# Clearing PSUM banks with one-column products on TensorE instead of copies on ScalarE, with registers read 2 or 4 at a time

## The chip, the cores and the metric

The kernel runs on one core of a Trainium2 chip. The metric is the device time of one execution in microseconds. Engines: PE (TensorE), PEld (its weight load), DVE (VectorE), ACT (ScalarE), POOL (GpSimd), SP (SyncE). A "q" behind a name means the engine's instruction queue, whose sequencer handles waits and register instructions.

## What is computed

Two graph blocks over one graph of 3125 nodes and 50000 edges, sorted by destination; 256 features, float32.

```python
def _gcn_conv(x, src, dst, W, b, n):
    xw = x @ W
    deg = segment_sum(ones, dst) + 1.0
    dinv = rsqrt(deg)
    agg = segment_sum(xw[src] * (dinv[src] * dinv[dst])[:, None], dst)
    return agg + (dinv * dinv)[:, None] * xw + b

# block 0: three such layers, relu after the first two
x = _layernorm(x + L0(x))
# block 1: the 32 largest of each row of x @ W_neigh, averaged over the edges
x = _layernorm(x + x @ W_self + segment_sum(maxk(x @ W_neigh, 32)[src], dst) / max(deg, 1))
```

The destinations are drawn as `3125 * uniform ** 2`, so low-numbered nodes have many edges and high-numbered ones few.

## The kernel before

The kernel never gathers rows. It first builds the dense matrix AT of edge counts (source by destination, f16, in SBUF), and then all four segment sums are matrix products with it (L1086 and L1096 in the TensorE block, from about 243 us to the end). The change touches only the first part, here called the builder.

**Steps.** The destinations are cut into 158 windows of 20 nodes (WIN, NW), the edges into 391 groups of 128 (NG). As the edges are sorted, each window needs the groups that reach into it; going through windows and groups in order like a staircase gives NSTEP = 158 + 391 - 1 = 548 steps. Each step is one product of TensorE (L1057): weights are a one-hot block over a source node's place in its tile (`lohot`, 128 x 128), the moving operand is a one-hot block over (source tile, node in the window) (`keyhot`, 128 x 500), and the product is added to the PSUM bank of its window. Which bank (the window number modulo 8) depends on the data: it is read from the table `bank_at` into a register, LOADS = 32 registers at a time (L1049), and the product's address is computed from it.

**VectorE** makes `keyhot` for every step (L748) and `lohot` for every eight (L745), in the function `hots`. `keyhot` is a ring of 8 (RING), so VectorE waits until step s - 8 has been counted (semaphore `s_cnt`).

**ScalarE** takes the windows in pairs (79 of them). For pair j it waits until its last step is counted (the count comes from the table `ends_at`, read at L580), copies the two banks into AT (L586, signals `s_done`), and then, but for the last four pairs, writes zeros over both banks (L591, signals `s_free` by 2). After pairs 37, 56, 68 and 78 (`last_of`) it issues three DMAs each that move rows of column sums (L597).

**SyncE** holds the gates. A gate is a group of 4 steps (GATE). From the table `gate_at` (read at L393) SyncE knows how many banks must have been freed before gate g, waits for that on `s_free` (L399), and raises `s_go`, on which TensorE waits before the gate's first step. The first eight banks are cleared ahead of the loop by eight one-column products with `start=True` into column 511 of each bank, which no step writes (L1044): the steps add with `start=False`, and after a product with `start=True` in a bank, the first addition to each other column overwrites what was there.

**Tables.** VectorE computes `bank_at`, `ends_at` and `gate_at` from the steps' places in PSUM (L754 to L771) before the loop; `nb` holds -512 times the window of each step. After the builder, TensorE sums degrees (L1065), VectorE adds the self loops (L784), ScalarE and VectorE split x (L607, L793), and L1086 starts.

Of the kernel before, what the change touches and what calls it, by code (L numbers as in the profile page):

```python
# [23 lines left out]
F32 = mybir.dt.float32  # L24
F16 = mybir.dt.float16
I32 = mybir.dt.int32
ACT = mybir.ActivationFunctionType
# [11 lines left out]
NW = 2 * -(-N // (2 * WIN))  # L39
# [7 lines left out]
NSTEP = NW + NG - 1  # L47
PIECES = 3
PS = 4 * -(-NSTEP // (4 * PIECES))
NS = PIECES * PS  # L50
BANKS = 8
# [1 line left out]
LOS = 8  # L53
LORING = 2
GATE = 4
LOADS = 32
NOWHERE = 32000
ROUND = 1.5 * 2 ** 23
BANK = 512

TURN = 1.5 * 2 ** 23 * BANK * BANKS


CT = 4
# [53 lines left out]
def gnn(nc, x, src, dst, w1, b1, w2, b2, w3, b3, wself, wneigh, out):  # L118
    def sb(name, shape, dt):
        return nc.alloc_sbuf_tensor(name, shape, dt).ap()  # L120

    def sem(name):
        return nc.alloc_semaphore(name)
# [9 lines left out]
    XS0 = 2 * 14 * D  # L133
    SX = sb("SX", [128, XS0 + (NT + XA) * 2 * D], F16)
# [12 lines left out]
    ident16 = sb("ident16", [128, TR], F16)  # L147
    minus16 = sb("minus16", [128, TR], F16)
    one16 = sb("one16", [128, 32], F16)
    zero32 = sb("zero32", [128, 1], F32)  # L150
    tabs = sb("tabs", [128, 8, NT], F32)
    deg, dinv, sdeg, rdeg, rneigh = (tabs[0:TR, i, :] for i in range(5))
    rdeg1 = tabs[0:TR, 6, :]
# [22 lines left out]
    KEYS = NT * WIN  # L176
# [4 lines left out]
    iota_key = S.bitcast(F16)[:, o:o + KEYS]  # L181
# [8 lines left out]
    NGATE = NS // GATE  # L190
    ends0 = -(-NGATE // 4) * 4
    gate_at = DG[0:1, 0:NGATE].bitcast(I32)
    ends_at = DG[0:1, ends0:ends0 + NW // 2].bitcast(I32)


    o = 0
# [14 lines left out]
    tmpk = scratch(NS)  # L211
    iota512, nb, fl = scratch(NS), scratch(NS), scratch(NS)
# [7 lines left out]
    P = nc.alloc_psum_tensor("P", [128, BANKS, BANK], F32).ap()  # L220
    Pf = P.rearrange("p b c -> p (b c)")
# [10 lines left out]
    s_dc = sem("dve_constants_ready")  # L232
# [5 lines left out]
    s_tab = sem("step_tables_ready")  # L238
# [1 line left out]
    s_los = sem("step_lo_one_hots_ready")  # L240
    s_go = sem("steps_may_go")
    s_cnt = sem("step_counted")
    s_free = sem("window_banks_free")
    s_done = sem("window_pair_evacuated")
    s_diag = sem("identities_ready")
    s_loops = sem("self_loops_added")
# [108 lines left out]
    with nc.Block() as block:  # L355

        @block.sync
        def _(sp):
# [11 lines left out]
            last = dst[0:(NG - 1) * GE].rearrange("(g e) -> g e", e=GE)[:, GE - 1:GE]  # L370
# [19 lines left out]
            gate = sp.alloc_register("gate")  # L390
            for j0 in range(0, NGATE, LOADS):
                n = min(LOADS, NGATE - j0)
                _, free = nc.values_load_multi_w_load_instructions(  # L393
                    gate_at[0:1, j0:j0 + n], engines=[mybir.EngineType.SP], min_val=1, max_val=NW,
                    skip_runtime_bounds_check_because="windows are numbered from 0 to NW - 1")
                for j in range(n):
                    sp.reg_alu(gate, sp.to_reg(free[j]), 1, ALU.max)
                    sp.wait_ge(s_free, gate)
                    sp.sem_inc(s_go, 1)  # L399

            sp.wait_ge(s_cnt, NSTEP)
# [164 lines left out]
        def _(act):  # L566
# [6 lines left out]
            PAIRS_W = NW // 2  # L573
# [3 lines left out]
            for j in range(PAIRS_W):  # L577
                if j % LOADS == 0:
                    n = min(LOADS, PAIRS_W - j)
                    _, ends = nc.values_load_multi_w_load_instructions(  # L580
                        ends_at[0:1, j:j + n], engines=[mybir.EngineType.Activation], min_val=1,
                        max_val=NSTEP, skip_runtime_bounds_check_because="counts of steps, at least one")
                b = 2 * j % BANKS
                act.reg_alu(count, act.to_reg(ends[j % LOADS]), 1, ALU.max)
                act.wait_ge(s_cnt, count)
                act.activation(ATt[:, :, 2 * WIN * j:2 * WIN * (j + 1)].rearrange("p t (b c) -> p b t c", b=2),  # L586
                               P[:, b:b + 2, 0:KEYS].rearrange("p b (t c) -> p b t c", c=WIN), ACT.Copy
                               ).then_inc(s_done, 1)
                if j < PAIRS_W - BANKS // 2:
                    act.wait_ge(s_done, j + 1)  # L590
                    act.activation(P[:, b:b + 2, 0:KEYS], zero32[:, :].unsqueeze(2).broadcast_to([128, 2, KEYS]),  # L591
                                   ACT.Copy).then_inc(s_free, 2)
                if j in last_of:
                    i = last_of.index(j)
                    act.wait_ge(s_done, j + 1)
                    for c in range(3):
                        act.dma_start(sums[c * NT:(c + 1) * NT, TR * SUMS[i]:TR * SUMS[i + 1]],  # L597
                                      ATt[TR + c:TR + c + 1, :, TR * SUMS[i]:TR * SUMS[i + 1]]
                                      ).then_inc(s_sums[i], 16)
# [81 lines left out]
        def _(dve):  # L681
# [11 lines left out]
            link(dve.memset(lastd, 0))  # L693
            dve.sem_inc(s_dc, 1)
            dve.memset(mhalf, -0.5)
            dve.memset(one16[:, :], 1.0)
            dve.memset(zero32[:, :], 0.0).then_inc(s_dc, 1)

            dve.wait_ge(s_edges, 16 * 6)
            dve.wait_ge(s_prev, 16 * GK)  # L700
# [5 lines left out]
            for a, b, size in scaled:  # L706
                last = dve.tensor_scalar(a, b, (size - 1) / 2, 1.0 / size, ALU.subtract, ALU.mult)
            link(last)
            for a, b, size in scaled:
                last = dve.tensor_scalar(a, a, ROUND, ROUND, ALU.add, ALU.subtract)  # L710
# [13 lines left out]
            for p in range(PIECES):  # L724
                ks = groups_of(p)
                for k in ks:
                    dve.tensor_scalar(ended[:, k, piece(p)], iota_s[:, piece(p)], gend[:, k:k + 1], None, ALU.is_gt)
                    last = dve.tensor_scalar(started[:, k, piece(p)], iota_s[:, piece(p)], gprev[:, k:k + 1], None,
                                             ALU.is_gt)
# [22 lines left out]
            for p in range(PIECES):  # L752
# [10 lines left out]
                if p < PIECES - 1:  # L763
                    for s in range(p * RING // 2, (p + 1) * RING // 2):
# [1 line left out]
            dve.wait_ge(s_places, PIECES + 1)  # L766
            dve.scalar_tensor_tensor(ends_at[0:1, :], P[0:1, EB, 1:NW:2], 1.0, iota_s[0:1, 1:NW:2], ALU.add, ALU.add)

            dve.tensor_scalar(gate_at[0:1, 0:NGATE - 1], nb[0:1, GATE - 1:NS - GATE:GATE], -1.0 / BANK, 1.0,
                              ALU.mult, ALU.add)  # L770
            dve.tensor_scalar(gate_at[0:1, NGATE - 1:NGATE], nb[0:1, NSTEP - 1:NSTEP], -1.0 / BANK, 1.0,  # L771
                              ALU.mult, ALU.add).then_inc(s_tab, 1)
            for s in range(RING, NSTEP):
                hots(s)

# [1 line left out]
            dve.wait_ge(s_dcol, 1)  # L777
            a = SUMS[3]
            dve.tensor_scalar(deg[:, 0:a], P[0:TR, DB, 0:a], 1.0, None, ALU.add).then_inc(s_degc, 1)
            dve.wait_ge(s_done, NW // 2)  # L780
            dve.wait_ge(s_diag, 1)
            step = AC + TR
            d = AT[0:TR, 0:(NT - 1) * step].rearrange("p (t c) -> p t c", c=step)[:, :, 0:TR]
# [230 lines left out]
        def _(pe):  # L1014
# [27 lines left out]
            pe.wait_ge(s_tlo, PIECES)  # L1042
            for b in range(BANKS):
                last = pe.matmul(P[:, b, BANK - 1:BANK], q16[:, 0, 0, :], q16[:, 0, 0, 0:1], start=True, stop=True)  # L1044
            last.then_inc(s_free, BANKS)
            for s in range(NSTEP):
                if s % LOADS == 0:
                    n = min(LOADS, NSTEP - s)
                    _, bank = nc.values_load_multi_w_load_instructions(  # L1049
                        bank_at[0:1, s:s + n], engines=[mybir.EngineType.PE], min_val=0, max_val=BANK * (BANKS - 1),  # L1050
                        skip_runtime_bounds_check_because="banks are numbered modulo BANKS")
                if s % GATE == 0:
                    pe.wait_ge(s_go, s // GATE + 1)
                pe.wait_ge(s_hots, s + 1)
                if s % LOS == 0:
                    pe.wait_ge(s_los, s // LOS + 1)
                pe.matmul(Pf[:, bass.ds(bank[s % LOADS], KEYS)], lohot[:, s // LOS % LORING, :, s % LOS], keyhot[:, s % RING, :],  # L1057
                          start=False, stop=True, skip_group_check=True).then_inc(s_cnt, 1)


            pe.wait_ge(s_done, (NW - BANKS) // 2 + 1)
            for a, b in zip(SUMS, SUMS[1:]):
                pe.wait_ge(s_sums[SUMS.index(a)], 16 * 3)
                for t in range(a, b):
# [221 lines left out]
```

## Time and profile before

| | |
|---|---|
| Median of 3 runs | 898.95 us (898.33 to 900.18) |
| Profiled execution | 896.05 us |
| Its span, first to last instruction | 894.2 us |
| Mean granted TensorE clock | 0.966 |
| Busy: PE / DVE / ACT | 806.3 / 456.6 / 215.5 us |
| First and last product of the steps | 26.4 / 236.4 us |

The span is that of the instructions of the core; the execution's own time is 1.85 us more. Times in the rows are microseconds from the start of the span, unless marked ns. A granted clock of 1.0 is 2.4 GHz and 0.5 is 1.2 GHz; a number between them is a mean over both. An instruction's recorded duration on TensorE includes the time in its pipeline, so starts that follow one another, and not durations, tell its rate.

### The profile page before, as it was taken

What the parts mean: (1) busy time and instruction counts of PE and PEld (TensorE: products, weight loads), DVE (VectorE), ACT (ScalarE), POOL (GpSimd) and SP (SyncE); (2) the same over time, 40 slices, a digit from 0 to 9 for tenths busy, and PEclk for the clock granted to TensorE, in tenths of its full rate; (3) what the DMA queues carried; (4) which work ended last, traced back from release to release, by engine and by line L of the source; (5) the groups of instructions that cost most, each with busy time, mean ns of one, the idle gap of its engine ahead of it and who ended that gap; (6) DMA issues with size and microseconds to landing.
All of it is one profiled execution on the core that took longest, in us unless ns stands there. A gap on an engine that the chain in (4) does not pass through costs nothing.

```text
span 894.2 us, 15674 instructions
## 1 busy us (share of the span) xinstructions
PE 806.3 (90%) x5180; PEld 560.5 (63%) x5180; DVE 456.6 (51%) x1445; ACT 215.5 (24%) x315; POOL 65.4 (7%) x103
## 2 busy tenths in 40 slices
PE   3777778676599999999999999999999999999996
PEld 1344444332346455555645555998899989999996
DVE  7899999887663212121411122147668767333222
ACT  1036787988830011010100000001111111100000
POOL 2000000000200000000000000021332221111000
PEclk9999898987799999999999999999999999999999
DMA  7100000000100000023000003302122143123110
GB/s 173 43 1 0 1 1 5 7 6 2 29 0 24 6 24 24 23 63 81 25 6 24 23 23 86 88 7 70 36 70 65 33 112 103 41 53 96 45 45 23
DMA packets 38030, 35.45 MB, mean 40 GB/s; under 512 B 3856, under 2 KB 37900, under 8 KB 37975
## 3 DMA queue, kind: packets, MB, share of 16 engines
q1 hardware_dynamic: 37615, 34.25, 14.8%
q10 hardware_dynamic: 360, 0.47, 0.4%
q8 instruction: 34, 0.56, 0.3%
q14 instruction: 21, 0.17, 0.1%
HBM read 19.77 MB, written 14.46 MB: 38 GB/s over the span
## 4 chain that ended last, share of the span: by engine, by line
PE 69%; DVE 15%; issue 6%; ACT 6%; DMA 1%; ACTq 1%; POOL 1%; SPq 1%; DVEq 0%; POOLq 0%
PE P L1086 30%; PE P L1096 25%; DVE SX L748 8%; ACT AT L586 5%; PE P L1057 4%; PE P L1158 4%; PE P L1208 3%; DVE lohot L745 2%; PE P L1141 2%; ACT P L591 1%; ACTq L597 1%; PE P L1196 1%; DVE SX L920 1%; DVE SX L991 1%; DVE B L985 1%
## 5 line engine op out<-in xcount | busy, mean ns | idle before, releaser
L1096 PE MATMUL P<-SX,AT 125*125 125x256 f16 x2500 | 278.7, 273 | 1.1 <-DVE SX L920 1.1
L1096 PEld LDWEIGHTS P<-SX,AT 125*125 (+1 forms) x2500 | 274.0, 137 | 2.7 <-issue 1.4
L1086 PE MATMUL P<-AT,SX 125*128 (+2 forms) x1400 | 271.3, 353 | 0.0
L1086 PEld LDWEIGHTS P<-AT,SX 125*128 125x128 f16 x1400 | 128.1, 97 | 136.1 <-issue 1.9
L1057 PE MATMUL P<-SX,lohot 128*128 128x500 f16 x548 | 158.3, 440 | 54.4 <-DVE SX L748 26.8
L1057 PEld LDWEIGHTS P<-SX,lohot 128*128 128x128 f16 x548 | 80.0, 148 | 132.3 <-issue 109.3
L748 DVE TENSOR_SCALAR SX<-SX 128x500 f16<-128x500 f16 x548 | 151.8, 345 | 3.0 <-PE P L1057 0.8
L586 ACT ACTIVATE AT<-P 128x1000 f16<-128x1000 f32 x79 | 78.1, 993 | 63.0 <-PE P L1057 62.9
L852 DVE SCALAR_TENSOR_TENSOR SX<-P,tabs,SX 125x256 f16<-125x256 f32 (+1 forms) x50 | 20.9, 477 | 129.4 <-ACT SX L623 129.4
L623 ACT ACTIVATE SX<-P,tabs 125x256 f16<-125x256 f32 (+1 forms) x50 | 19.8, 474 | 242.1 <-PE P L1158 242.1
L591 ACT ACTIVATE P<-zero 128x1000 f32<-128x1000 f32 x75 | 75.5, 1007 | 6.9
L920 DVE SCALAR_TENSOR_TENSOR SX<-P,tabs,SX 125x256 f32<-125x256 f32 x50 | 21.8, 476 | 84.6 <-PE P L1096 76.4
L745 DVE TENSOR_TENSOR lohot<-SX 128x1000 f16<-128x1000 f16 x69 | 46.6, 676 | 20.7 <-PE P L1057 20.3
L862 DVE TENSOR_SCALAR SX<-P 128x1000 f16<-128x1000 f32 (+1 forms) x14 | 15.2, 1088 | 68.8 <-PE P L1086 42.1
L985 DVE MAX8 B<-SX 125x8 f32<-125x256 f32 x100 | 37.4, 414 | 9.6 <-ACT SX L649 9.3
L541 POOL TENSOR_TENSOR SX<-SX,B 125x1024 f32<-125x1024 f32 (+1 forms) x7 | 14.8, 2113 | 354.5 <-DMA SX<-in_x 354.5
L991 DVE MATCH_REPLACE8 SX<-B,SX 125x256 f32<-125x256 f32 x100 | 40.2, 408 | 0.0
L1208 PE MATMUL P<-W,DG 128*125 128x512 f16 x150 | 34.6, 379 | 1.0 <-DVE DG L961 1.0
L871 DVE TENSOR_TENSOR SX<-P,SX 128x1000 f16<-128x1000 f32 (+1 forms) x7 | 7.6, 1087 | 50.6 <-ACT SX L614 50.6
L664 ACT ACTIVATE SX<-SX 125x256 f16<-125x256 f32 (+1 forms) x25 | 9.6, 417 | 83.9 <-DVE SX L995 83.8
L914 DVE TENSOR_SCALAR SX<-SX,mv,rstd 125x256 f32<-125x256 f32 x50 | 18.7, 414 | 18.6 <-POOL rstd L535 18.6
L1208 PEld LDWEIGHTS P<-W,DG 128*125 128x125 f16 x150 | 20.0, 136 | 11.1 <-DVE DG L961 1.2
(116 smaller groups left out, 362.7 us busy)
## 6 DMA issues: line engine op xcount, KB each, us to landing
SX<-xparts SPq DMA_DIRECT2D x15, 448.0 KB
SX<-in_x SPq DMA_DIRECT2D x12, 448.0 KB
xparts<-SX SPq DMA_DIRECT2D x10, 448.0 KB
base<-SX SPq DMA_DIRECT2D x25, 112.0 KB
SX<-base SPq DMA_DIRECT2D x6, 448.0 KB
out<-SX SPq DMA_DIRECT2D x12, 224.0 KB
xparts<-SX SPq DMA_DIRECT2D x23, 112.0 KB
SX<-xparts SPq DMA_DIRECT2D x15, 52.0 KB
```

Of the source, the lines that this page charges most:

```text
L586: act.activation(ATt[:, :, 2 * WIN * j:2 * WIN * (j + 1)].rearrange("p t (b c) -> p b t c", b=2), P[:, b:b + 2, 0:KEYS].rearrange("p b (t ...
L591: act.activation(P[:, b:b + 2, 0:KEYS], zero32[:, :].unsqueeze(2).broadcast_to([128, 2, KEYS]), ACT.Copy).then_inc(s_free, 2)
L745: dve.tensor_tensor(lohot[:, s // LOS % LORING, 0:TR, :], iota_lo, steplo[:, s:s + LOS].unsqueeze(1).broadcast_to([128, TR, LOS]), ALU.is_ ...
L748: dve.tensor_scalar(keyhot[:, s % RING, :], iota_key, stepkey[:, s:s + 1], None, ALU.is_equal).then_inc(s_hots, 1)
L920: last = dve.scalar_tensor_tensor(ring_tile(k, j), P[0:TR, bank + j // 2, (j % 2) * D:(j % 2 + 1) * D], scale[:, bass.ds(t0 + j, 1)], ring ...
L985: dve.max(top8[0:TR, v, r, :], row).then_inc(s_topk, 1)
L991: dve.match_replace(neigh_left[v], top8[0:TR, v, r, :], row, GONE).then_inc(s_topk, 1)
L1057: pe.matmul(Pf[:, bass.ds(bank[s % LOADS], KEYS)], lohot[:, s // LOS % LORING, :, s % LOS], keyhot[:, s % RING, :], start=False, stop=True ...
L1086: last = pe.matmul(P[:, 2 * (k % 2) + h, 0:nt * TR], lhs, rhs, start=first and u == 0 and a == 0, stop=final and u == n - 1 and a == 1)
L1096: last = pe.matmul(P[0:TR, bank + j // 2, (j % 2) * D:(j % 2 + 1) * D], lhs, rhs, start=first and u == 0 and a == 0 and j % 2 == 0, stop=f ...
L1158: last = pe.matmul(P[0:TR, 6 + j // 2, (j % 2) * D:(j % 2 + 1) * D], hT[:, a, kt, j * TR:(j + 1) * TR], w, start=kt == 0 and (a, b) == PRO ...
L1208: last = pe.matmul(P[0:TR, 6 + slot2(k, j), :], x1T[:, slot2(k, j), a, h, :], W4p[h][b], start=h == 0 and (a, b) == PRODUCTS[0], stop=h == ...
```

## The change

TensorE takes over the clearing. At each gate from step 8 on, it reads two registers (`clear_at`) with the banks of the next two pairs of windows after the pair in which the previous step lies, waits for its gate, and issues four products of one column with `start=True` into column 511 of these banks, at register addresses. ScalarE's zero copies (L591) and the semaphore `s_free` go. `s_done` now starts at FREE = 4 and counts evacuated pairs; the gate waits on it until the pair two before that of the previous step is evacuated. VectorE's tables change: `gate_at` is computed from the previous gate's last step, and `clear_at` is new. All reads of registers in the builder (TensorE's banks, SyncE's gates, ScalarE's ends) are of 4 registers instead of 32.

```diff
-LOADS = 32
+LOADS = 4
+FREE = BANKS // 2
+TWO = 1.5 * 2 ** 23 * BANK * 2
@@ tables
-    zero32 = sb("zero32", [128, 1], F32)
+    clear_at = SX[0:1, XS0:XS0 + 4 * 2 * NGATE].bitcast(I32).rearrange("p (g c) -> p g c", c=4)
@@ SyncE
-                    sp.wait_ge(s_free, gate)
+                    sp.wait_ge(s_done, gate)
@@ ScalarE, after the evacuation of pair j
-                if j < PAIRS_W - BANKS // 2:
-                    act.wait_ge(s_done, j + 1)
-                    act.activation(P[:, b:b + 2, 0:KEYS], zero32[:, :].unsqueeze(2).broadcast_to([128, 2, KEYS]),
-                                   ACT.Copy).then_inc(s_free, 2)
                 if j in last_of:
-                    act.wait_ge(s_done, j + 1)
+                    act.wait_ge(s_done, FREE + j + 1)
@@ VectorE
-            dve.memset(zero32[:, :], 0.0).then_inc(s_dc, 1)
-            dve.tensor_scalar(gate_at[0:1, 0:NGATE - 1], nb[0:1, GATE - 1:NS - GATE:GATE], -1.0 / BANK, 1.0,
-                              ALU.mult, ALU.add)
-            dve.tensor_scalar(gate_at[0:1, NGATE - 1:NGATE], nb[0:1, NSTEP - 1:NSTEP], -1.0 / BANK, 1.0,
-                              ALU.mult, ALU.add).then_inc(s_tab, 1)
+            pair = nb[0:1, GATE - 1:NS - GATE:GATE]
+            near, turns = (tmpk[0:1, 0:3 * NGATE].rearrange("p (q g) -> p q g", g=NGATE),
+                           iota512[0:1, 0:2 * NGATE].rearrange("p (q g) -> p q g", g=NGATE))
+            link(dve.tensor_scalar(near[:, 2, 1:], pair, BANK / 2, TWO, ALU.add, ALU.add))
+            for q in range(2):
+                last = dve.tensor_scalar(near[:, q, 1:], near[:, 2, 1:], TWO, 2.0 * BANK * (q + 1), ALU.subtract,
+                                         ALU.subtract)
+            link(last)
+            link(dve.tensor_scalar(turns[:, :, 1:], near[:, 0:2, 1:], BANK * (BANKS - 2) / 2, TURN, ALU.add, ALU.add))
+            dve.memset(gate_at[:, 0:1], FREE)
+            dve.tensor_scalar(gate_at[:, 1:], near[:, 0, 1:], -0.5 / BANK, FREE - 2.0, ALU.mult, ALU.add)
+            dve.scalar_tensor_tensor(clear_at[:, 1:, 0:2].rearrange("p g q -> p q g"), turns[:, :, 1:], TURN,
+                                     near[:, 0:2, 1:], ALU.subtract, ALU.subtract).then_inc(s_tab, 1)
@@ TensorE
-            last.then_inc(s_free, BANKS)
+            last.then_inc(s_done, FREE)
                 if s % GATE == 0:
+                    if s >= BANKS:
+                        _, ahead = nc.values_load_multi_w_load_instructions(
+                            clear_at[0:1, s // GATE, 0:2], engines=[mybir.EngineType.PE], min_val=0,
+                            max_val=BANK * (BANKS - 2),
+                            skip_runtime_bounds_check_because="pairs are numbered modulo BANKS // 2")
                     pe.wait_ge(s_go, s // GATE + 1)
+                    if s >= BANKS:
+                        for q in range(2):
+                            for b in range(2):
+                                pe.matmul(Pf[:, bass.ds(ahead[q] + (b * BANK + BANK - 1), 1)], iota_key[:, 0:128],
+                                          iota_key[:, 0:1], start=True, stop=True, skip_group_check=True)
```

## Rows read from the trace of the kernel before

**Rows 1.** The page: its chain that ended last, and one of its groups.

```profile
PE P L1086 30%; PE P L1096 25%; DVE SX L748 8%; ACT AT L586 5%; PE P L1057 4%; PE P L1158 4%; PE P L1208 3%; DVE lohot L745 2%; PE P L1141 2%; ACT P L591 1%; ACTq L597 1%; PE P L1196 1%; DVE SX L920 1%; DVE SX L991 1%; DVE B L985 1%
...
L591 ACT ACTIVATE P<-zero 128x1000 f32<-128x1000 f32 x75 | 75.5, 1007 | 6.9
```

**Rows 2.** Stretches: busy time of PE, PEld, DVE, ACT, POOL; granted clock, DMA.

```profile
24.00:138.00 114.00, 88.42 (x326) 46.88 (x322) 106.70 (x352) 61.22 (x62) 0.00 (x0) 0.93 0.02 6
...
176.00:216.00 40.00, 26.91 (x91) 12.90 (x91) 32.35 (x105) 36.23 (x38) 0.00 (x0) 0.87 0.03 4
216.00:230.00 14.00, 10.92 (x27) 3.97 (x26) 9.63 (x28) 11.64 (x13) 0.00 (x0) 0.51 0.04 5
```

**Rows 3.** Line L1057, from 20 to 140 us and from 140 to 240.

```profile
L1057 PE MATMUL P<-SX,lohot x320: 372/377/633, 26.4 to 137.8; 128*128 128x500 f16 x160
...
L1057 PE MATMUL P<-SX,lohot x228: 372/377/639, 140.2 to 236.4; 128*128 128x500 f16 x114
```

**Rows 4.** Timeline of VectorE; start, duration, then the instructions.

```profile
79.40 2.16 DVE L748 TENSOR_SCALAR SX<-SX 128x500 f16<-128x500 f16 x8
...
82.07 2.16 DVE L748 TENSOR_SCALAR SX<-SX 128x500 f16<-128x500 f16 x8
```

**Rows 5.** Chain that ended last, in order of time: start, us, what.

```profile
154.54 1.90 ACTq L597
...
160.62 1.00 ACT AT L586
...
162.64 1.00 ACT AT L586
```

**Rows 6.** Waits from 24 to 240 us, of VectorE and of SyncE's queue.

```profile
DVE lohot L745 <- PE P L1057: 20.3, 23, 3.3
...
SPq L399 <- ACT P L591: 185.6, 73, 16.1
```

**Rows 7.** Register reads: two of L1049, then L393; ns min/median/max, first and last start.

```profile
L1049 PEldq TENSOR_LOAD <-bank_at x1: 335/335/335, 234.1 to 234.1; - x1
...
L1049 PEldq TENSOR_LOAD <-bank_at x1: 2132/2132/2132, 137.8 to 137.8; - x1
...
L393 SPq TENSOR_LOAD <-DG x3: 1865/1867/1877, 57.9 to 162.8; - x3
...
L393 SPq TENSOR_LOAD <-DG x1: 961/961/961, 217.6 to 217.6; - x1
```

**Rows 8.** Sequencer instructions of L1057 and L1054 in the burst at 140 us.

```profile
L1057 PEldq FUSED_REGOPS  x8: 37/37/37, 140.1 to 141.0; - x8
...
L1054 PEldq EVENT_SEMAPHORE  x1: 51/51/51, 140.6 to 140.6; - x1
```

**Rows 9.** Timeline from 18 to 34 us: weight loads of single steps.

```profile
27.62 0.17 PEld L1057 LDWEIGHTS P<-SX,lohot 128*128 128x128 f16 x1 [0.25 <-issue]
...
28.04 0.17 PEld L1057 LDWEIGHTS P<-SX,lohot 128*128 128x128 f16 x1 [0.25 <-issue]
...
31.79 2.11 PEld L1057 LDWEIGHTS P<-SX,lohot 128*128 128x128 f16 x10 [0.25 <-issue]
```

**Rows 10.** Timeline at 23.7 us: the eight products of L1044.

```profile
23.76 0.37 PE L1044 MATMUL P<-AT 128*128 128x1 f16 x8 [4.35 <-DVE DG L771]
```

**Rows 11.** Chain that ended last, from the tables to the first step.

```profile
23.45 0.20 DVE DG L769
...
23.73 2.06 SPq L393
...
25.93 0.02 SPq L399
...
26.06 0.02 SPq L399
...
26.36 3.98 PE P L1057 x9
```

**Rows 12.** Timeline at the end of the builder.

```profile
235.50 3.67 ACT L586 ACTIVATE AT<-P 128x1000 f16<-128x1000 f32 x4
```

More of the change, by code:

```diff
@@ L242, in gnn @@
     s_cnt = sem("step_counted")
-    s_free = sem("window_banks_free")
     s_done = sem("window_pair_evacuated")
@@ L695, in _ @@
             dve.memset(mhalf, -0.5)
-            dve.memset(one16[:, :], 1.0)
-            dve.memset(zero32[:, :], 0.0).then_inc(s_dc, 1)
+            dve.memset(one16[:, :], 1.0).then_inc(s_dc, 1)
             dve.wait_ge(s_edges, 16 * 6)
@@ L779, in _ @@
             dve.tensor_scalar(deg[:, 0:a], P[0:TR, DB, 0:a], 1.0, None, ALU.add).then_inc(s_degc, 1)
-            dve.wait_ge(s_done, NW // 2)
+            dve.wait_ge(s_done, FREE + NW // 2)
             dve.wait_ge(s_diag, 1)
@@ L1058, in _ @@
                           start=False, stop=True, skip_group_check=True).then_inc(s_cnt, 1)
-            pe.wait_ge(s_done, (NW - BANKS) // 2 + 1)
+            pe.wait_ge(s_done, FREE + (NW - BANKS) // 2 + 1)
             for a, b in zip(SUMS, SUMS[1:]):
```

## The prediction

> **What bounds the kernel now.** I read the page's share lines first, then the chain that ended last, then a table of stretches, then single lines inside the stretch that the change touches. TensorE is busy in nearly every stretch of the page, but that is an average: the change lies wholly in the first 240 us, where the matrix of edge counts is built in 548 steps (L1057), and there TensorE is not the limit. Of the whole chain the builder takes only DVE L748 8%, ACT L586 5%, L1057 4%, L745 2% and L591 1% [rows 1]; from 243 us on, the two product loops L1086 and L1096 carry it, and nothing of the change touches them.
>
> The builder has two regimes. From 24 to 138 us, 320 steps are done; VectorE is busy 106.7 of 114 us and ScalarE 61.2 [rows 2, 3]. VectorE makes one block of right-hand one-hots per step and one block of left ones per eight; eight steps start every 2.67 us (79.40, 82.07) [rows 4], 0.333 us per step or 1.33 us per gate of four. From 138 to 236 us the other 228 steps are done [rows 3], 0.42 us each, and ScalarE is busy 36.2 of 40 us in the stretch 176 to 216 [rows 2]. The chain there alternates evacuation, clear, evacuation: 160.62, 162.64, one pair of windows every 2.02 us [rows 5], of which 1.00 us is the evacuation [rows 5] and 1.01 us the clear [rows 1]. The clears also reach the rest of the chain through SP, whose gate wait at L399 is released by L591 [rows 6].
>
> The windows are drawn from the data. Counting from the formula of the reference, the 79 pairs of windows take 47, 20, 17, 13 steps at the start and 4 to 6 each in the second half. At 5 steps a pair VectorE would need 5 x 0.333 = 1.67 us where ScalarE takes 2.02. So about 0.35 us per pair for some 46 pairs, 16 us, plus the catching up after ScalarE's DMA issues, is what the clears cost. With no clears and no new cost VectorE alone would set the pace: 67.5 groups of eight after 27.0 us, 67.5 x 2.67 = 180 us, last step at about 207.5 us instead of 236.4 [rows 3], 29 us less.
>
> **What is removed.** 75 clears of 1.01 us [rows 1] leave ScalarE, which keeps 79 evacuations and is then far from any limit. The zero constant goes too, worth nothing. The long register reads go: on TensorE's queue one read of 32 registers takes 2.13 us [rows 7], seventeen times in 548 steps, and meanwhile the queue feeds nothing. In the first regime these are covered: VectorE runs up to eight steps ahead of TensorE (a ring of eight), and all its waits for TensorE at L745 come to 20.3 us over the whole builder [rows 6].
>
> **What is added to TensorE's queue.** This is the term that I think decides. Everything that uses a register passes through TensorE's sequencer. In an undisturbed burst with the one-hots ready, eight address computations (FUSED_REGOPS) of L1057 start between 140.1 and 141.0 us, with one plain wait (L1054) among them [rows 8]: 0.9 us for seven intervals and a wait. I take 0.115 us for each product with a register address, and 0.105 us for a separate wait. The recorded ends are rounded to 0.1 us, so the product can cost 0.10 to 0.13. The array itself needs less: at full clock ten steps' weight loads take 2.11 us, (2.11 - 0.14) / 9 = 0.22 us from one to the next [rows 9], and a one-column product starts 0.03 us after the last (eight in 0.37 us, the last of them 0.165 long) [rows 10].
>
> Per gate of four steps, from step 8 on, TensorE's sequencer then does:
> - one read of four bank registers. The trace has exactly one such read, at 234.1 us: 0.335 us [rows 7]. To the next instruction 0.06 us (the read at 137.8 ends at 139.93, and the first address computation follows at 140.1 with a separate wait between) [rows 7, 8]. Together 0.395.
> - one read of two clear registers. Not in the trace. Between 4 and 32 registers the slope is (2.131 - 0.335) / 28 = 0.064 us a register, which gives 0.335 - 2 x 0.064 = 0.207; the other bound is that it costs as much as four, 0.335. I take 0.207, as the slope is large beside what is left over at zero registers, plus 0.06: 0.267.
> - four one-column products with register addresses, 4 x 0.115 = 0.46. Lower bound 4 x 0.03 = 0.12, if the sequencer passed them as fast as those with fixed addresses.
> - four steps, 4 x 0.115 = 0.46, and a separate wait in every second gate (two semaphores before the step), 0.05.
> Sum 0.395 + 0.267 + 0.46 + 0.51 = 1.63 us per gate, 0.41 us per step. Against that stand 1.33 us of VectorE and 4 x 0.22 + 4 x 0.03 = 1.0 us of the array. The sequencer becomes the bound, in both regimes: slower than the 0.35 us per step of the first (320 steps in 111 us), and about equal to the 0.42 of the second. Today the same accounting gives, for 32 steps, 2.13 + 0.06 + 8 x (0.105 + 0.46) = 6.7 us against VectorE's 10.7, which is why the long reads hide.
>
> The Trainium skill, "DMA: Bandwidth & Descriptors", section on latency and other measured facts, gives a register read a floor of about 600 ns. The one row of four registers shows 335 ns on TensorE's queue, so the trace does not agree. By the skill's figure the gate would cost (0.60 - 0.335) + (0.60 - 0.207) = 0.66 us more, an estimate of +89 us.
>
> **What moves elsewhere.** SyncE reads its gates four at a time: ten registers took 0.961 and 32 took 1.867 us [rows 7], slope 0.041, so four take about 0.71; with four gates of 0.13 us (25.93, 26.06) [rows 11] that is 1.3 us per 6.5 us, hidden under TensorE's sequencer. ScalarE reads four counts every four pairs, hidden now that it idles half its time. Its twelve DMA issues (L597, three after each of pairs 37, 56, 68 and 78) are dear, the third of the first group alone 1.90 us [rows 5], the group about 3; a pair now has about 1 us of slack, so a delay is made good in three pairs.
>
> The gate also becomes stricter: before a gate after a step in pair p, pair p-2 must be evacuated, where before it was the pair four earlier than the gate's last step that had to be evacuated and cleared. Behind this wait stand the clears and all four steps, and then VectorE's ring. Counted over the step list, the last step of pair p-2 lies at least 6 steps before the gate (twice 6, seven times 7, otherwise 8 and more). Six steps are 6 x 0.41 = 2.4 us; the release needs 0.38 (product) + 1.0 (evacuation) + 0.1 + 0.43 (from SyncE's wait at 25.93 to the first step at 26.36) [rows 3, 5, 11] = 1.9. It is covered; at VectorE's pace it would just be (2.0).
>
> At the start, VectorE makes the tables by seven small dependent operations where it had two, and one such operation holds the chain for about 0.2 us, with a wait behind it for about 0.3 [rows 11]: about +1.4 us. Against that SyncE's first read shrinks from 2.06 us to about 0.8. First step at 26.6 instead of 26.36.
>
> **The sum.** First step 26.6; rest of gate 0 0.46; gate 1 0.96; 135 gates x 1.63 = 220.2; less one dispatch 0.1: last step starts at 248.1 us, before 236.4 [rows 3], +11.7. Behind the last step ScalarE had four evacuations queued up (235.50 to 239.17) [rows 12], 2.7 us after the last step's start; with a free ScalarE it is two, 2.2 us: -0.5. From there to the end all is as before, shifted. +11.2 us: 896.05 + 11.2 = 907.3 for the profiled execution. That execution lies 2.9 us below the median of 898.95, so a median of 910.2; I say 910.
>
> Its own range: the second read at 0.335 instead of 0.207, +17; a dispatch at 0.10 to 0.13 over eight per gate, -16 to +16. 894 to 928.
>
> **The clock.** The granted clock is 0.93 from 24 to 138 us, 0.87 later, 0.51 from 216 to 230 [rows 2] (0.87 holds for 176 to 216), so it changes between 2.4 and 1.2 GHz. At 1.2 GHz a step takes 0.42 us (27.62, 28.04) [rows 9], a gate 4 x 0.42 + 4 x 0.05 = 1.88 us, more than the sequencer's 1.63. An isolated slow stretch is absorbed by products queued ahead; a lasting one is not.
>
> **Rivals.**
> - Dispatch is cheap (10%): the clears pass at the array's 0.03 us. Gate 1.63 - 0.34 = 1.29, below VectorE's 1.33, VectorE bounds: last step about 207.5 instead of 236.4, tail as above, 898.95 - 29 = 870. For it: the eight fixed one-column products; against: the clears have register addresses, and those of L1057 show 0.115. This is the rival of the other sign, and it decides at 1.55 us per gate (-0.08 x 137 = -11). The Trainium skill, "TensorE: Matmul & The Clock Gate", Part 1, states that starts of small products never come closer than about 25 ns; by that rule, read as the whole price of a clear, the time is this rival's, and the trace agrees for fixed addresses (0.03).
> - Half of that (9%): clears at 0.06 to 0.08, -19 to -30 on the sum but never below VectorE: 880 to 893.
> - TensorE's array in the slow clock throughout (7%): the share of a gate that the array works at full clock is 1.0 / 1.63 = 61%, between the 0.22 / 0.333 = 66% of the first regime (granted 0.93) and the 5 x 0.22 / 2.02 = 54% of the second (0.87), which speaks against it; the stretch 216 to 230 at 0.51 [rows 2] speaks for it. Then 137 x (1.88 - 1.63) = +34: 944.
> - Short reads have SyncE's price, 0.71 and 0.63 us (4%): +0.80 per gate, +108: 1018.
> - The stricter gate waits (6%): 0.5 us at perhaps 20 of the close gates, +10: 920.
> - The forecast itself: 64%.
>
> **How the numbers follow.** Below 882 lie the cheap dispatch and a little of the half case (11%), above 932 the slow clock and the dear reads with a tail (10%): range 882 to 932. Within 0.2% (1.8 us, about what this measurement can tell from none) lies a strip of the forecast's lower end, 5%; faster 22% (10 + 9 + 3 of the forecast's lower end); slower 73%.
>
> **What would show it.** L591 gone and ScalarE's busy time down by 75 us. If I am right, starts of the steps come at 1.6 us per gate evenly from 27 to 248 us, VectorE waits for TensorE in every group of eight, SyncE waits for ScalarE hardly at all, and reads at TensorE's queue last about 0.33 and 0.21 us, 272 of them. Step wrong: read durations near 0.2 and 0.1, or address computations closer than 0.1 us at the clears; then VectorE is busy throughout at 2.67 us per eight.

## The result and the profile after

The changed kernel takes 967.9 us (966.22 to 969.49, 4 runs) against 898.64 us for the kernel before beside it: a ratio of 1.0767, 95% interval 1.0735 to 1.08, 69 us slower. The forecast had the direction and the bound that causes it, but only 11 of the 69 us; the time lies outside its range.

The page of the changed kernel: first its chain that ended last, by line, then three of its groups. L1075 is the product of a step (L1057 before), L1070 a clearing product, L746 and L743 VectorE's one-hots.

```profile
PE P L1104 27%; PE P L1114 24%; PE P L1075 17%; PE P L1070 6%; PE P L1176 3%; PE P L1226 3%; PE P L1159 2%; ACT AT L589 1%; POOL tabs L529 1%; PE P L1214 1%; DVE SX L998 1%; DVE SX L927 1%; DVE B L992 1%; DVE SX L746 0%; DVE stats L934 0%
...
L589 ACT ACTIVATE AT<-P 128x1000 f16<-128x1000 f32 x79 | 78.9, 1003 | 210.9 <-PE P L1075 210.9
...
L1070 PE MATMUL P<-SX 128*128 128x1 f16 x540 | 71.3, 176 | 37.2 <-issue 32.6
...
L743 DVE TENSOR_TENSOR lohot<-SX 128x1000 f16<-128x1000 f16 x69 | 46.9, 679 | 58.4 <-PE P L1075 58.4
```

Where VectorE and ScalarE carried the builder before [rows 1], TensorE's steps and clears now carry 23% of the chain and VectorE almost nothing. ScalarE has lost its 75 us of zeros and waits for TensorE 211 us; VectorE waits for it at every group of eight, 58 us in place of 20 [rows 6]. So neither of the two old limits is left. The stretches (busy time of PE, PEld, DVE, ACT, POOL, then the granted clock) show that the old two regimes have become one: VectorE is busy 71% in both.

```profile
24.00:100.00 76.00, 64.01 (x295) 34.43 (x296) 53.85 (x168) 8.03 (x8) 0.00 (x0) 0.89 0.04 9
200.00:260.00 60.00, 50.89 (x232) 27.54 (x232) 42.38 (x132) 21.76 (x23) 0.00 (x0) 0.86 0.05 6
```

The single lines of TensorE's queue in the whole kernel: the bank reads (L1056), the clear reads (L1061), the address computations of steps and clears, and the products. Columns as in [rows 7].

```profile
L1056 PEldq TENSOR_LOAD <-bank_at x137: 328/333/554, 25.2 to 304.7; - x137
...
L1061 PEldq TENSOR_LOAD <-SX x135: 535/537/811, 27.7 to 305.1; - x135
...
L1075 PEldq FUSED_REGOPS  x548: 37/37/42, 25.9 to 306.6; - x183
...
L1075 PE MATMUL P<-SX,lohot x548: 371/427/639, 26.0 to 307.1; 128*128 128x500 f16 x183
...
L1070 PEldq FUSED_REGOPS  x540: 46/48/51, 28.3 to 306.1; - x180
```

Here is the result in two numbers. The read of two registers lasts 0.537 us, more than the read of four at 0.333, and 135 gates from 27.7 to 305.1 us are (305.1 - 27.7) / 134 = 2.07 us each. The last step starts at 307.1 instead of 236.4 us [rows 3], 70.7 later; what follows the last step is 966.1 - 307.1 = 659.0 us against 894.2 - 236.4 = 657.8 before. All of the loss lies in the builder.

One gate in the timeline of the changed kernel shows what the array does meanwhile:

```profile
120.04 1.07 PE L1075 MATMUL P<-SX,lohot 128*128 128x500 f16 x4
...
121.55 0.55 PE L1070 MATMUL P<-SX 128*128 128x1 f16 x4 [0.44 <-issue]
122.04 0.64 PEld L1075 LDWEIGHTS P<-SX,lohot 128*128 128x128 f16 x4
```

The last of four steps ends at 121.1; then the array does nothing until 121.55, as the queue reads registers; then four clears, 0.125 us apart ((0.55 - 0.175) / 3); the next steps start at 122.04, 2.00 us after the first. "Issue" is the page's word for a wait on nothing that it can name; here it is the time that TensorE's own queue needs.

### The profile page after: what moved, and what is told of

Read it like the earlier page. It is cut to its first block, busy times and chain, and to the rows that moved or that the text cites. A ratio compares the mean times of both kernels' runs of the same rounds, so it can differ in the third digit from the quotient of the medians.

```text
span 966.1 us, 17382 instructions
## 1 busy us (share of the span) xinstructions
PE 891.0 (92%) x5720; PEld 610.7 (63%) x5720; DVE 471.5 (49%) x1449; ACT 144.2 (15%) x240; POOL 66.7 (7%) x103
## 4 chain that ended last, share of the span: by engine, by line
PE 85%; issue 6%; DVE 5%; ACT 1%; POOL 1%; ACTq 1%; SPq 0%; DVEq 0%; DMA 0%; POOLq 0%
PE P L1104 27%; PE P L1114 24%; PE P L1075 17%; PE P L1070 6%; PE P L1176 3%; PE P L1226 3%; PE P L1159 2%; ACT AT L589 1%; POOL tabs L529 1%; PE P L1214 1%; DVE SX L998 1%; DVE SX L927 1%; DVE B L992 1%; DVE SX L746 0%; DVE stats L934 0%
## 5 line engine op out<-in xcount | busy, mean ns | idle before, releaser
L1075 PE MATMUL P<-SX,lohot 128*128 128x500 f16 x548 | 180.7, 463 | 3.9 <-SPq L402 0.4
L746 DVE TENSOR_SCALAR SX<-SX 128x500 f16<-128x500 f16 x548 | 159.7, 346 | 22.9 <-PE P L1075 18.3
L1070 PEld LDWEIGHTS P<-SX 128*128 128x128 f16 x540 | 52.0, 99 | 113.4 <-issue 100.1
L1070 PE MATMUL P<-SX 128*128 128x1 f16 x540 | 71.3, 176 | 37.2 <-issue 32.6
L1075 PEld LDWEIGHTS P<-SX,lohot 128*128 128x128 f16 x548 | 77.7, 148 | 38.6 <-issue 19.6
L743 DVE TENSOR_TENSOR lohot<-SX 128x1000 f16<-128x1000 f16 x69 | 46.9, 679 | 58.4 <-PE P L1075 58.4
L529 POOL TENSOR_TENSOR tabs<-tabs 125x3 f32<-125x3 f32 (+1 forms) x3 | 6.5, 2190 | 302.5 <-DVE tabs L786 302.5
```

The lines of the kernel that those rows point to most:

```text
L743: dve.tensor_tensor(lohot[:, s // LOS % LORING, 0:TR, :], iota_lo, steplo[:, s:s + LOS].unsqueeze(1).broadcast_to([128, TR, LOS]), ALU.is_ ...
L746: dve.tensor_scalar(keyhot[:, s % RING, :], iota_key, stepkey[:, s:s + 1], None, ALU.is_equal).then_inc(s_hots, 1)
L1070: pe.matmul(Pf[:, bass.ds(ahead[q] + (b * BANK + BANK - 1), 1)], iota_key[:, 0:128], iota_key[:, 0:1], start=True, stop=True, skip_group_c ...
```

## The experiments

The theory after the result (Q): TensorE's queue bounds the builder. Each gate costs what its queue does, and a register read costs a fixed part, 0.27 us for each whole group of four registers, and 0.23 for each left over. For TensorE's 4, 2 and 32 registers this gives 0.34, 0.53 and 2.23 us; measured are 0.333, 0.537 and 2.132, so 0.26 for a four fits better. SyncE's reads have the same form with smaller sizes. Its 4 and 32 (0.296, and 1.867 in [rows 7]) give 0.07 fixed and 0.224 a four, its 2 (0.472) gives 0.20 a single. Its read of ten, two fours and two singles, then comes to 0.92 us; [rows 7] has 0.961. ScalarE's last read is one of three, 0.703 us where its fours take 0.310 (median): 0.21 a single. Reads of one register alone are in no run. SyncE's reads in the changed kernel, first one of four, then the last, of two, and ScalarE's last, of three:

```profile
L396 SPq TENSOR_LOAD <-DG x1: 296/296/296, 293.8 to 293.8; - x1
...
L396 SPq TENSOR_LOAD <-DG x1: 472/472/472, 302.0 to 302.0; - x1
...
L583 ACTq TENSOR_LOAD <-DG x1: 703/703/703, 302.8 to 302.8; - x1
```

Rivals: the array and its lower clock (C); the place of the new table (P); the stricter gate (G). Each experiment below was timed against the kernel before on the same chip (896.5 to 898.9 us). "Last step" is the start of the last product of the builder.

**1. Reading more registers to spend less time.**

```diff
-                            clear_at[0:1, s // GATE, 0:2], engines=[mybir.EngineType.PE], min_val=0,
+                            clear_at[0:1, s // GATE, 0:4], engines=[mybir.EngineType.PE], min_val=0,
```

The two added columns are zero and unused.

> The changed kernel, whose read of the two clear registers is widened to four (two of them unused). Theory Q (the sequencer of TensorE's queue bounds, and a register read costs about 0.07 us + 0.27 us for each whole group of four registers + 0.23 us for each register left over): the read falls from 0.54 to 0.33 us, 135 x 0.205 = 28 us less, 940 us, although more is read. Rival C (the array at the lower clock bounds): nothing changes, 966 to 970. Rival P (the read is dear because of where its table lies): the read stays at 0.54 or rises, 968 or more.

Measured: 944.9 us, ratio 1.0521 (1.0471 to 1.0572), 23 us below the change. The clear read of this kernel, and its steps:

```profile
L1062 PEldq TENSOR_LOAD <-SX x135: 327/328/333, 28.2 to 278.0; - x135
...
L1076 PE MATMUL P<-SX,lohot x548: 372/376/636, 26.5 to 279.8; 128*128 128x500 f16 x183
```

0.328 us from the same table in the same place: P falls. The last step starts at 279.8, 27.3 us earlier, as Q said. Some 5 us of these did not reach the end, because the part behind the builder was 664.0 us long here, against 659.0. In it TensorE waits once for 3.9 us for VectorE (L922 to L1215; the longest such wait of the changed kernel is 0.9), and the granted clock is 0.92 from 750 to 765 us. Why that wait came is not shown.

**2. One read of eight.** Banks and clear addresses of a gate lie side by side in one table with rows of eight (the lines that fill it, and the read of two that goes, are left out below).

```diff
-                if s % LOADS == 0:
-                    _, bank = nc.values_load_multi_w_load_instructions(bank_at[0:1, s:s + n], ...)
+                if s % GATE == 0:
+                    _, bank = nc.values_load_multi_w_load_instructions(tables[s // PS][0:1, s % PS // GATE, :], ...)
+                    ahead = bank[4:6]
```

> The changed kernel with the four bank registers and the two clear registers in one table, read together, eight registers a gate. Theory Q: 0.07 + 2 x 0.27 = 0.60 us and one gap of 0.06 in place of 0.33 + 0.54 and two gaps, 0.33 us less per gate, 135 x 0.33 = 45 us less, 923 us. Rival C: 966 to 970. Rival P (the table in SX is dear): the first 92 gates read eight from SX at over 0.8 us, gain under 15 us.

Measured: 928.6 us, 1.0329 (1.0277 to 1.0381). The reads from SX take

```profile
L1064 PEldq TENSOR_LOAD <-SX x92: 587/590/1137, 25.2 to 181.9; - x92
```

0.590 us for two whole fours. The last step starts at 262.9, 44.2 earlier; again the part behind is long (664.6, with one such wait of 3.5 us).

**3. The reads alone.** The kernel before with `LOADS = 4`; ScalarE clears as before.

```diff
-LOADS = 32
+LOADS = 4
```

> The kernel before with nothing changed but LOADS 32 to 4: ScalarE still clears. Theory Q: per gate 0.39 + 0.11 + 0.46 = 0.96 us of sequencer, below VectorE's 1.33, so it stays hidden; the seventeen idle stretches of 2.1 us on TensorE's queue go, VectorE's waits (20 us) shrink, and the builder ends 8 to 15 us earlier: 884 to 891 us. Rival C (many small reads break up TensorE's work, its granted clock falls and costs time): the clock in the builder falls below 0.9 and the time is 900 or more.

Measured: 886.45 us, 0.9882 (0.9832 to 0.9932), 1.2% faster than before. This half of the change is a gain, and it was there to be had alone. Its last step starts at 226.9, 9.5 earlier, and the granted clock from 24 to 75 us rose to 0.94 (0.91 before) and from 75 to 138 to 1.00 (0.94). Of the 9.5 us, 1.7 lie ahead of the first step, which starts at 24.7 instead of 26.4 us; SyncE's first read, 2.06 us long before [rows 11], is of four registers now. VectorE's waits for TensorE at `lohot` fall from 20.3 [rows 6] to 13.3 us.

**4. Bank reads of 32 in the changed kernel.**

```diff
+PLOADS = 32
-                if s % LOADS == 0:
-                    n = min(LOADS, NSTEP - s)
+                if s % PLOADS == 0:
+                    n = min(PLOADS, NSTEP - s)
```

> The changed kernel with TensorE's bank registers read 32 at a time again; clears, their reads and all else as changed. Theory Q: per 32 steps one read of 2.13 + 0.06 us in place of eight of 0.39: 0.94 us less, 17 x 0.94 = 16 us less, 952 us. Rival C: the idle stretches lower the clock further, so 968 or more.

Measured: 952.0 us, 1.0595 (1.054 to 1.0649), as Q said: where the queue bounds, one read of 32 (2.137 us here) beats eight of four. The small reads help only where the queue does not bound.

**5. No clears.** Here the banks are not cleared.

```diff
-                    if s >= BANKS:
-                        for q in range(2):
-                            for b in range(2):
-                                pe.matmul(Pf[:, bass.ds(ahead[q] + (b * BANK + BANK - 1), 1)], ...)
```

> The changed kernel with the four clearing products of each gate left out (banks are not cleared, so the counts are wrong); both register reads stay. Theory Q (TensorE's sequencer): a gate falls by 4 x 0.124 = 0.50 us from 2.02 to 1.52, still above VectorE's 1.33: 135 x 0.50 = 67 us less, with the array's waiting some 5 more: 895 to 901 us. Rival C (the array and its clock): four one-column products are 0.1 us of array work, 135 x 0.1 = 14 us less, 954. Rival G (the stricter gate is what costs): nothing changes.

Measured: 869.2 us, 0.9693 (0.9677 to 0.971), 30 us less than expected. The expectation was for another kernel than ran: with no use left for the two registers, their read had been dropped as well, and TensorE's queue has 137 reads of four and no others. It then needs 0.96 us a gate by the accounting of experiment 3, and VectorE bounds (busy 169.9 of 170 us):

```profile
30.00:200.00 170.00, 139.29 (x511) 71.50 (x510) 169.89 (x574) 70.66 (x71) 0.00 (x0) 1.00 0.02 3
```

So clears and their reads together cost the change at least 967.9 - 869.2 = 99 us, as VectorE stops the gain, and taking the zeros off ScalarE, with small reads, is worth 28 us as long as nothing has to be done in their place.

**6. One read of eight, no clears.** The same cut in the kernel of experiment 2; the banks are not cleared, and the read stays, as its first four registers are needed.

> The kernel with one read of eight registers a gate, and the clearing products left out as well (counts wrong). Theory Q: 0.59 + 0.06 + 0.05 + 0.48 = 1.18 us a gate, below VectorE's 1.33, so VectorE bounds: the builder ends some 25 us before that of the kernel before, 870 to 876 us. This is what free clears would be worth. Rival G (the stricter gate waits for the evacuation): 890 or more, with waits of TensorE for SyncE.

Measured: 873.6 us, 0.9742 (0.9717 to 0.9767). Against experiment 2 the four clears alone are worth 55 us, and would be worth more if VectorE did not stop the gain. VectorE bounds again (169.1 of 170 us), and the stricter gate, which both of these kernels keep, holds nothing up: TensorE waits for SyncE 1.9 us in all. G falls.

**7. Reads of two in the kernel before**, with ScalarE clearing.

```diff
+PLOADS = 2
-                if s % LOADS == 0:
-                    n = min(LOADS, NSTEP - s)
+                if s % PLOADS == 0:
+                    n = min(PLOADS, NSTEP - s)
```

> The kernel before with ScalarE's clears, SyncE and ScalarE reading four registers at a time, TensorE two at a time. Theory Q: two reads of 0.54 + 0.06 a gate and 0.57 for the steps, 1.76 us in place of 0.96, so the sequencer bounds in both regimes: the builder ends at about 267 us, 927 us, although each read asks for half of what the four-register one asks. If a read's price grew with its registers from 0.33 at four (the prediction's line, 0.21 for two), a gate would be 1.11 us and nothing would change: 886.

Measured: 932.3 us, 1.0391 (1.0373 to 1.0408). Against experiment 3 this is 46 us slower for reads of half the size:

```profile
L1050 PEldq TENSOR_LOAD <-bank_at x274: 530/533/1192, 24.2 to 268.6; - x137
```

The same 0.533 us from another table, without any clearing product. The price of a read of two belongs to the count, not to the table or to the clears.

**8. The stricter gate alone**, in the kernel of experiment 3.

```diff
-            dve.tensor_scalar(gate_at[0:1, 0:NGATE - 1], nb[0:1, GATE - 1:NS - GATE:GATE], -1.0 / BANK, 1.0,
-                              ALU.mult, ALU.add)
-            dve.tensor_scalar(gate_at[0:1, NGATE - 1:NGATE], nb[0:1, NSTEP - 1:NSTEP], -1.0 / BANK, 1.0,
-                              ALU.mult, ALU.add).then_inc(s_tab, 1)
+            near = tmpk[0:1, 0:2 * NGATE].rearrange("p (q g) -> p q g", g=NGATE)
+            link(dve.tensor_scalar(near[:, 0, 1:], nb[0:1, GATE - 1:NS - GATE:GATE], BANK / 2, TWO, ALU.add, ALU.add))
+            link(dve.tensor_scalar(near[:, 1, 1:], near[:, 0, 1:], TWO, -1.0 / BANK, ALU.subtract, ALU.mult))
+            dve.memset(gate_at[:, 0:1], BANKS)
+            dve.tensor_scalar(gate_at[:, 1:], near[:, 1, 1:], 6.0, float(NW), ALU.add, ALU.min).then_inc(s_tab, 1)
```

> The kernel before with reads of four everywhere (886 us) and the gate rule of the change: before a gate after a step in pair p, pair p-2 must be evacuated and cleared. Theory Q: six steps at least lie between, so 0 to 6 us more, 886 to 892. Rival G (the stricter gate costs much): over 20 us more.

Measured: 889.8 us, 0.9926 (0.9908 to 0.9944): 3 us above experiment 3, whose interval it touches; the spans of the two profiled executions are 885.3 and 884.5. TensorE's waits for SyncE rise from 22.2 to 24.8 us. By the two ratios the gate costs (0.9926 - 0.9882) x 897 = 4 us, with an uncertainty of 5: a few us at most, and perhaps nothing.

**9. Half the clears.** One bank of each pair is not cleared; both registers stay in use.

```diff
-                            for b in range(2):
+                            for b in range(1):
```

> The changed kernel with two clearing products a gate in place of four: one bank of each of the two pairs, the other is not cleared (counts wrong). Both register reads stay in use. Theory Q: 2 x 0.124 = 0.25 us less a gate, 135 x 0.25 = 34 us less, 934 us or a little below. Rival C (the array's own time counts): two one-column products of 0.03 us, 7 us less, 961.

Measured: 931.8 us, 1.0367 (1.0339 to 1.0394): 36 us for two products a gate, 0.13 us each. C, with 7 us, falls.

**10. Each clear twice.**

```diff
-                            for b in range(2):
+                            for b in (0, 1, 0, 1):
```

> The changed kernel with each clearing product issued twice, eight a gate. Theory Q: 4 x 0.124 = 0.50 us more a gate, 135 x 0.50 = 67 us more, 1035 us, and the granted clock does not rise. Rival C: 4 x 0.03 = 0.12 us more, 984.

Measured: 967.9 us, 1.0776 (1.0746 to 1.0806), to the tenth the time of the change. Both theories missed. The steps of this kernel, then its clearing products and their address computations:

```profile
L1075 PE MATMUL P<-SX,lohot x548: 372/417/644, 26.3 to 308.1; 128*128 128x500 f16 x183
...
L1070 PE MATMUL P<-SX x1080: 163/165/211, 29.7 to 307.2; 128*128 128x1 f16 x180
L1070 PEldq FUSED_REGOPS  x540: 46/48/51, 28.7 to 307.1; - x180
```

There are twice the products but still 540 address computations: an address once computed served the second product. 540 more products cost next to nothing: from the first to the last step it is 281.8 us here and 281.1 in the change, at the same granted clock, 0.86. So the cost in experiments 6 and 9 is neither the array's nor the product's passage through the queue: it comes with the computation of an address from a register, once for each new address. That mends Q: the queue bounds, and it counts reads and addresses, not products.

**11. Clears shared.** One read of eight; TensorE clears one bank of each pair, ScalarE the other (the tables of experiment 2 and the gate's rule are left out below).

```diff
-                            for b in range(2):
+                            for b in (1,):
+                if j < PAIRS_W - BANKS // 2:
+                    act.activation(P[:, b, 0:KEYS], zero32[:, :].broadcast_to([128, KEYS]),
+                                   ACT.Copy).then_inc(s_free, 1)
```

> One read of eight registers a gate; TensorE clears one bank of each of the two pairs by a one-column product, ScalarE writes zeros over the other bank only. Theory Q: the sequencer needs 0.59 + 0.06 + 0.25 + 0.53 = 1.43 us a gate, ScalarE about 1.0 + 0.55 us a pair, VectorE 1.33 a gate: 135 x 1.43 + 2 = 195 us for the builder's loop against 201 with reads of four and all clears on ScalarE (886): 876 to 884 us, faster than both kernels. If ScalarE's pair or the stricter gate holds it up: 886 or more.

Measured: 896.7 us, 0.9975 (0.9956 to 0.9995), a miss by 13 us for the sum; the time lies on the other branch that was named, 886 or more. ScalarE's half clear took 0.590 us where I had 0.55, and its DMA issues again stood in the chain near 194 us. The last step starts at 232.0, 5.1 us behind experiment 3 instead of 6 ahead: (230.2 - 25.2) / 136 = 1.51 us a gate against the 1.43 worked out. The other 6 us lie behind the builder (663.7 us, with a wait of 3.4 us like that of experiment 1). Not a version to keep.

**12. Reads of eight in the kernel before**, on TensorE; ScalarE clears.

> The kernel before with SyncE and ScalarE reading four registers at a time and TensorE eight. Theory Q: the reads stay hidden under VectorE and ScalarE at 0.59 us for every second gate as at 0.33 for each: 884 to 889, the same as with fours (886).

Measured: 887.3 us, 0.9879 (0.9847 to 0.9912), the same as experiment 3. Where VectorE and ScalarE bound, fours or eights make no difference. Experiments 3 and 12 beat both kernels.

Clears at fixed addresses would have isolated the address computation too; they were not tried, because they would write a bank while ScalarE reads it.

## Why the prediction was wrong

**What held.** The bound moved to TensorE's sequencer, in both regimes, and not to the array, to VectorE or to a wait. Starts are even from 27 to 307 us (at 2.07 us a gate, not 1.6), VectorE waits for TensorE in every group of eight (68 waits), and the reads number 137 + 135 = 272. The read of four was 0.335 and is 0.333. The price of a product with a register address was put at 0.115, and the clears measure 0.13 (36.1 us / 270 in experiment 9); the lower end of 0.03 for them, from products with fixed addresses, is far off: experiments 6 and 9 both exclude it. SyncE's reads and ScalarE's DMA issues stayed hidden. The stricter gate was costed at nothing and costs a few us at most in experiment 8; in the changed kernel TensorE waits 4.4 us in all for SyncE.

**The step that failed** is the second term of the gate: "one read of two clear registers", 0.207 us with an upper end of 0.335. It is 0.537. I laid a line through four and 32 registers and took the read of four as the most that a smaller one could cost. Both are wrong, because a read's price is not a line in its registers: experiments 1 and 2 show 0.33 for four and 0.59 for eight, 7 shows 0.53 for two. The difference is 135 x 0.33 = 44.6 us. The hint was in [rows 7]: SyncE's ten registers took 0.961, more than half of its 1.867 for 32, and I read them as a high fixed cost of SyncE. As two fours and two singles they nearly fit SyncE's later 0.296 and 0.472 (0.92 us by these).

**The rest of the gap.** Predicted last step 248.1, measured 307.1: 59.0 us. The trace has the start of every instruction in TensorE's queue. Taken from one start to the next and added up, they fill 280.3 of the 281.1 us between the first and the last step:

| in TensorE's queue | predicted, us | measured, us |
|---|---|---|
| 135 reads of four banks | 135 x 0.395 = 53.3 | 54.0 |
| 135 reads of two clear registers | 135 x 0.267 = 36.0 | 80.9 |
| 540 clears | 135 x 0.46 = 62.1 | 71.3 |
| steps and separate waits of 137 gates | 137 x 0.51 = 69.9 | 74.1 |

So the read of two is 44.9 us of the 59.0, the clears (0.132 us each, not 0.115) are 9.2, the steps 4.2 and the bank reads 0.7. The first step came 0.6 us earlier than worked out, and the tail was 1.2 us longer than before where I had 0.5 shorter.

The array's lower clock is not among the terms, though a step's median duration is 0.427 us against 0.377 before. The builder of the changed kernel, then that of experiment 1 (columns as in [rows 2]):

```profile
24.00:307.00 283.00, 240.69 (x1095) 129.85 (x1096) 199.18 (x613) 77.05 (x77) 0.00 (x0) 0.86 0.03 5
...
24.00:280.00 256.00, 220.75 (x1096) 127.36 (x1097) 194.38 (x615) 77.28 (x78) 0.00 (x0) 0.99 0.03 5
```

At 0.99 the same clears and steps take 71.7 and 74.0 us in the queue, at 0.86 71.3 and 74.1. From the first to the last step experiment 1 needs 253.3 us, 27.8 less than the change, and the shorter read alone accounts for 135 x 0.209 = 28.2.

**The range.** It ended at 932 with the read's upper end at 0.335. The dear-read rival, with SyncE's price from its line, gave 1018 with 4%. (The half case's upper end should read 910 - 19 = 891, not 893; nothing hangs on it.) A bound for an operation that the trace does not show was taken from one reading of the rows, and the other reading, which had a row for it, was left outside. The Trainium skill's figure of about 600 ns for a register read ("DMA: Bandwidth & Descriptors", latency and other measured facts) was set aside on the row of four; for two registers the trace now has 537 ns, near that figure, and for four 293 to 335 in most reads, on three engines, well below it. By that figure for both reads the sum would have been 907 + 89 = 996 us: an estimate, 28 us too high where mine was 58 too low.

The Trainium skill's rule on small products ("TensorE: Matmul & The Clock Gate", Part 1, starts no closer than about 25 ns) was made a rival at 10%. Experiment 10 agrees with it: the closest starts of its clearing products are 25 ns apart, and the second product at an address already computed was free. My mistake would have been to take it for the whole price of a clear, which experiment 9 puts at 0.13 us.

## What to carry to other kernels

Cost each new instruction on the queue that issues it, not on the engine that runs it: here four products worth 0.1 us of array work cost 0.5 us of addresses. When a kernel reads registers in a tight loop, count them in fours and let none be left over (two registers cost 0.54 us here, four 0.33), reuse an address once computed, and see in the trace whether the queue or another engine bounds before making reads small. Where a change has two halves, run them apart: here the reads gave 1.2% and the clears on top of them, with their reads and the gate, cost eight times as much (967.9 - 886.5 = 81 us).

## What the runs showed of the hardware that was not expected

- A register read takes 0.293 to 0.335 us for four registers, 0.59 for eight, 2.13 for 32, but 0.53 for two on TensorE; on SyncE 0.472 for two and 0.961 for ten; on ScalarE 0.31 for four (median) and 0.70 for three. Single reads can be longer: 0.48 for a four on ScalarE at 292.7 us.
- 540 further one-column products at addresses already computed added nothing to 967.9 us, and 0.7 us to the 281.1 between the first and the last step.
- A small difference in spacing goes with a large one in the granted clock: 0.99 with reads of four in experiment 1 (24 to 280 us), a gate every 1.86 us ((278.0 - 28.2) / 134), and 0.86 in the changed kernel (24 to 307 us), which issues the same products every 2.07 us. Twice the clearing products at about that spacing (experiment 10) leave it at 0.86. The lower clock cost the changed kernel no time in the builder (above).
